# Rows of one field of every fourth tile loaded one by one by SP, in place of a Pool gather

**Trace summary.** One profiled execution on the slowest core, in us unless ns is written; L12 is line 12 of the kernel. 1 busy time (PEld: TensorE's weight loads), 2 busy tenths in 40 slices (PEclk: granted clock), 3 DMA queues, 4 the chain that ended last, 5 costly groups with the idle time before them and its releaser, 6 DMA issues.

```text
span 466.9 us, 13894 instructions
## 1 busy us (share of the span) xinstructions
PE 431.1 (92%) x5606; PEld 369.4 (79%) x5606; DVE 375.1 (80%) x635; ACT 243.0 (52%) x541; POOL 342.9 (73%) x363
## 2 busy tenths in 40 slices
PE   0659966999999999999999999999999999999997
PEld 0228855889898888989888798888979888898976
DVE  6995986598986898798977799877987979878732
ACT  1874845427283653718365272745627184562823
POOL 5775787777777777777777777777777777777772
PEclk9758987999999999999999999999999999999999
DMA  6796531111112111111101111121111111011110
GB/s 198 250 267 194 145 74 14 17 38 14 27 15 40 15 18 20 14 36 14 25 13 18 32 13 26 13 36 15 13 24 15 36 13 26 13 13 15 14 16 7
DMA packets 24343, 21.04 MB, mean 45 GB/s; under 512 B 8784, under 2 KB 23168, under 8 KB 24192
## 3 DMA queue, kind: packets, MB, share of 16 engines
q1 hardware_dynamic: 12608, 14.60, 10.5%
q0 software_dynamic: 11488, 6.09, 9.9%
q10 hardware_dynamic: 224, 0.03, 0.0%
HBM read 20.67 MB, written 0.02 MB: 44 GB/s over the span
## 4 chain that ended last, share of the span: by engine, by line
POOL 68%; issue 23%; PE 7%; DMA 1%; DVE 0%; ACT 0%; POOLq 0%; ACTq 0%; DVEq 0%
POOL rows L399 68%; PE pw L803 1%; PE pt L834 1%; PE pf L783 1%; PE pf L784 1%; PE pt L760 1%; DMA rows<-in_table,fslot 0%; PE pt L842 0%; DMA fbase<-in_field_base 0%; PE pf L874 0%; ACT xt L973 0%; PE pw L748 0%; DVE scaled L602 0%; PE pt L825 0%; PE pf L796 0%
## 5 line engine op out<-in xcount | busy, mean ns | idle before, releaser
L399 POOL DMA_INDIRECT rows<-in_table,fslot x359 | 342.7, 955 | 115.0 <-issue 111.7
L783 PE MATMUL pf<-own_high,q_hot 128*128 128x462 f32 x399 | 158.5, 397 | 2.3 <-DVE q_hot L564 2.3
L784 PE MATMUL pf<-own_rest,q_hot 128*128 128x462 f32 x399 | 149.7, 375 | 0.0
L928 ACT ACTIVATE weight<-pw 128x784 f32<-128x784 f32 x128 | 106.4, 866 | 35.5 <-PE pw L748 34.4
L834 PEld LDWEIGHTS pt<-xt,w_sb 128*128 128x128 f32 x840 | 97.8, 193 | 1.3
L834 PE MATMUL pt<-xt,w_sb 128*128 128x128 f32 x840 | 98.3, 277 | 0.0
L783 PEld LDWEIGHTS pf<-own_high,q_hot 128*128 128x128 f32 x399 | 75.9, 190 | 16.4 <-issue 5.4
L784 PEld LDWEIGHTS pf<-own_rest,q_hot 128*128 128x128 f32 x399 | 76.2, 191 | 7.7
L520 DVE TENSOR_TENSOR lo_hot<-lo,beside 128x2048 bf16<-128x2048 bf16 x64 | 77.6, 1212 | 0.0
L574 DVE SCALAR_TENSOR_TENSOR picked<-cand_of,ocand,pf 128x462 f32<-128x462 f32 x57 | 39.4, 691 | 36.1 <-PE pf L784 36.0
L936 ACT ACTIVATE title_sums<-pt 128x128 f32<-128x128 f32 x16 | 4.4, 276 | 109.6 <-PE pt L760 109.6
(11 more groups left out here) (125 smaller groups left out, 316.2 us busy)
## 6 DMA issues: line engine op xcount, KB each, us to landing
rows<-in_table,fslot POOLq DMA_INDIRECT x359, 2.4
piece<-in_own_table SPq DMA_DIRECT2D x10, 231.0 KB, 3.7
q_row<-q_rows SPq DMA_DIRECT2D x15, 128.0 KB
xt<-in_own_table SPq DMA_DIRECT2D x7, 231.0 KB, 3.9
w_sb<-in_w SPq DMA_DIRECT2D x1, 1536.0 KB
h<-in_own_table SPq DMA_DIRECT2D x6, 231.0 KB
weight<-in_video_t SPq DMA_DIRECT2D x1, 1024.0 KB
scaled<-in_own_table SPq DMA_DIRECT2D x4, 231.0 KB, 4.7
```

The lines of the kernel that those rows point to most:

```text
L399: pool.indirect_dma_start(out=rows[s][:, f, :], out_offset=None, in_=table, in_offset=bass.IndirectOffsetOnAxis(ap=fslot[s][:, f:f + 1], a ...
L783: nc.tensor.matmul(pcand, hot[:, j, :], own_high[k][:, j, :], start=(j == 0), stop=False)
L784: last = nc.tensor.matmul(pcand, hot[:, j, :], own_rest[k][:, j, :], start=False, stop=(j == JS - 1))
L928: nc.scalar.activation(weight[:, :, first_item:first_item + n * GI].rearrange("p h (n i) -> p i h n", i=GI), pw[:, 2 * half:2 * half + 2, ...
```

**Old kernel.**

- median of 3 runs: 467.01 us (466.84 to 467.41)
- the profiled execution: its own time, span: 468.68 us, 466.9 us
- TensorE busy: 431.1 us (92%)
- VectorE busy: 375.1 us (80%)
- Pool busy, in 359 gathers of 0.955 us: 342.7 us
- ScalarE busy: 243.0 us (52%)
- a gather, issue to landing (median): 2.4 us
- chain that ended last: Pool's gathers, "issue": 68%, 23% of the span

**Reference program.**

```python
emb = second_tables[f_idx, idx] * Xv[:, :, None]          # 2048 x 26 x 32
fm_first_order = first_tables[f_idx, idx] * Xv
sum_emb = sum(emb, axis=1)
fm_second_order = 0.5 * (sum_emb * sum_emb - sum(emb * emb, axis=1))
title_emb = sum(title_table[title_feature] * title_value[:, :, None], axis=1)
video_emb = video_feature @ video_W.T + video_b
deep_emb = concatenate([emb.reshape(B, F * E), title_emb, video_emb], axis=1)
x = relu(relu(deep_emb @ W1 + b1) @ W2 + b2)
total = sum(fm_first_order, axis=1) + sum(fm_second_order, axis=1) + sum(x, axis=1) + bias[0]
```

**Modification.** For tiles 5, 9 and 13, field 21 is not gathered by Pool. The row numbers of these three tiles come to the chip laid out along rows, are clamped in the prologue beside those of the four looked-up fields, and stay in SBUF. SP reads them eight at a time into registers and starts one load of one table row (132 bytes) for each item, 128 per tile, in four quarters of 32, one quarter behind each of the reloads of the four tiles ahead. ScalarE copies the 128 rows into the tile's buffer at the end of the tile before, and VectorE waits for that copy. The loops of Pool, VectorE and ScalarE now run over four tiles instead of two, and SP's loop is unrolled.

```diff
+SP_FIELD = G - 1
+SP_TILES = range(5, TILES - 2, 4)
+PER_TILE = P // 4
+HALF = P // 2
+AT_ONCE = 8
...
+def pooled_of(t):
+    return [f for f in range(G) if not (t in SP_TILES and f == SP_FIELD)]
...
# SP
+            def load_rows(n, quarter):
+                t = SP_TILES[n]
+                if quarter == 0:
+                    sp.wait_ge(sp_slots_ready, 1)
+                    if n > 0:
+                        sp.wait_ge(rows_taken, n)
+                own_field = table[SP_FIELD * V:(SP_FIELD + 1) * V, :]
+                for p in range(quarter * PER_TILE, (quarter + 1) * PER_TILE, AT_ONCE):
+                    _, slots = nc.values_load_multi_w_load_instructions(
+                        sp_slots[2 * n + p // HALF:2 * n + p // HALF + 1, p % HALF:p % HALF + AT_ONCE],
+                        engines=[mybir.EngineType.SP], min_val=0, max_val=V - 1,
+                        skip_runtime_bounds_check_because="the row's number is clamped when it is made")
+                    for i, slot in enumerate(slots):
+                        sp.dma_start(sp_rows[p + i:p + i + 1, :], own_field[bass.ds(slot, 1), :]
+                                     ).then_inc(sp_loaded, 16)
+
+            for t in range(TILES - 3):
+                reload_q(t + 3, 1 - t % 2)
+                if t % 2 == 0 and t // 2 + 2 < PAIRS:
+                    reload_words(t // 2 + 2)
+                if t > 0 and (t - 1) // 4 < len(SP_TILES):
+                    load_rows((t - 1) // 4, (t - 1) % 4)
...
# Pool
-            with pool.Fori(1, PAIRS - 1) as u:
-                for s in range(2):
-                    pool.wait_ge(index_ready, 2 * u + s + 1)
+            with pool.Fori(0, len(SP_TILES)) as v:
+                for n in range(4):
+                    pool.wait_ge(index_ready, 4 * v + n + 3)
                     pool.sem_inc(gathers_begun, 1)
-                    for f in range(G):
-                        gather(s, f, gathered[s])
+                    for f in pooled_of(n + 2):
+                        gather(n % 2, f, gathered[n % 2])
...
# VectorE
+                nc.vector.tensor_copy(sp_slots, own_row[NR:NS, 0:HALF]).then_inc(sp_slots_ready, 1)
...
-            with dve.Fori(1, PAIRS - 1) as u:
-                for s in range(2):
-                    tile(u, s)
+            with dve.Fori(0, len(SP_TILES)) as v:
+                for n in range(4):
+                    if n == 3:
+                        dve.wait_ge(rows_taken, v + 1)
+                    fewer = {1: 0, 3: 1}.get(n)
+                    tile(2 * v + n // 2 + 1, n % 2,
+                         None if fewer is None else v * 16 * (2 * G - 1) + 16 * (G * (n // 2 + 2) + extra_of(1) - fewer))
...
# ScalarE
+            def take_rows(t, rounds):
+                act.wait_ge(sp_loaded, P * 16 * rounds)
+                act.wait_ge(scaled_ready, t - 1)
+                nc.scalar.activation(rows[1][:, SP_FIELD, :], sp_rows[:], ACT.Copy).then_inc(rows_taken, 1)
...
-            with act.Fori(1, PAIRS - 1) as u:
-                for s in range(2):
-                    tile(u, s)
+            with act.Fori(0, len(SP_TILES)) as v:
+                for n in range(4):
+                    tile(2 * v + n // 2 + 1, n % 2)
+                    if n == 2:
+                        take_rows(4 * v + SP_TILES[0], v + 1)
```

More of the change, by code:

```diff
@@ L140, in build @@
         count16 = sb("count16", [Q, P], i16)
-        wneg = sb("wneg", [Q, WORDS])
         wsum = sb("wsum", [Q, WORDS])
@@ L147, in build @@
         wrest = [sb(f"wrest{k}", [Q, WORDS]) for k in range(PARTS - 1)]
+        wneg = wrest[PARTS - 2]
+        sp_rows = sb("sp_rows", [P, EA])
         counting = sb("counting", [Q, P], bf16)
@@ L173, in build @@
         NR = TILES * OWN
+        NS = NR + 2 * len(SP_TILES)
         early_rows = rows[1][:].rearrange("p f e -> p (f e)")
-        own_row = early_rows[0:NR, 0:P].bitcast(i32)
-        own_neg = early_rows[0:NR, P:2 * P]
+        own_row = early_rows[0:NS, 0:P].bitcast(i32)
+        own_neg = early_rows[0:NS, P:2 * P]
         own_w = early_rows[0:NR, 2 * P:3 * P].bitcast(i32)
         own_m = early_rows[0:NR, 3 * P:4 * P].bitcast(i32)
-        own_q = sb("own_q", [NR, P], f16)
+        own_rows_all = sb("own_rows_all", [NS, P], f16)
+        own_q = own_rows_all[0:NR, :]
+        sp_slots = own_rows_all[NR:NS, :].bitcast(i32)
         ident = sb("ident", [P, P])
@@ L285, in build @@
         gathers_begun = sem("gathers_begun")
+        sp_loaded = sem("sp_loaded")
+        rows_taken = sem("rows_taken")
+        sp_slots_ready = sem("sp_slots_ready")
         gathered = [sem(f"gathered{s}") for s in range(2)]
@@ L546, in own_rows @@
                 dve.wait_ge(q_step, 3)
-                nc.vector.tensor_scalar(own_w, own_row, LO_BITS, None, ALU.arith_shift_right).then_inc(q_step, 1)
+                nc.vector.tensor_copy(sp_slots, own_row[NR:NS, 0:HALF]).then_inc(sp_slots_ready, 1)
+                nc.vector.tensor_scalar(own_w, own_row[0:NR, :], LO_BITS, None, ALU.arith_shift_right).then_inc(q_step, 1)
                 dve.wait_ge(q_step, 4)
@@ L552, in own_rows @@
                 dve.wait_ge(q_step, 6)
-                nc.vector.scalar_tensor_tensor(own_q[:], own_w, float(-QS), own_row, ALU.mult,
+                nc.vector.scalar_tensor_tensor(own_q, own_w, float(-QS), own_row[0:NR, :], ALU.mult,
                                                ALU.add).then_inc(q_step, 1)
@@ L588, in second_bias, with extra_of, fields @@
                 nc.vector.tensor_tensor(h2[:], b2_sb[:], sums, ALU.add).then_inc(h2_biased, 1)
-            def fields(u, s, prepared):
+            def extra_of(s):
+                return sum(len(gathered_of(n)) - G for n in range(s, 2, 2))
+            def fields(u, s, prepared, arrived=None):
                 t = 2 * u + s
-                extra = sum(len(gathered_of(n)) - G for n in range(s, 2, 2))
-                dve.wait_ge(gathered[s], G * 16 * u + (G + extra) * 16)
+                dve.wait_ge(gathered[s], G * 16 * u + (G + extra_of(s)) * 16 if arrived is None else arrived)
                 if not isinstance(t, int) or t > 0:
@@ L669, in _, with tile @@
             nc.vector.tensor_copy(fvalue_p, fvalue[:, 0, :]).then_inc(value_moved, 1)
-            def tile(u, s):
+            def tile(u, s, arrived=None):
                 t = 2 * u + s
@@ L678, in split @@
                             subtract_high(n)
-                fields(u, s, prepared=True)
+                fields(u, s, prepared=True, arrived=arrived)
                 one_hots(u + s, 1 - s, [2])
@@ L1071, in _ @@
                     act.wait_ge(q_step, 7)
-                    act.dma_start(q_rows[0, :, :], own_q[:]).then_inc(q_written, 16)
+                    act.dma_start(q_rows[0, :, :], own_q).then_inc(q_written, 16)
                 for n in pieces:
@@ L1109 @@
     own[:, :V] = table[G:]
+    own_index = np.zeros((TILES * OWN + 2 * len(SP_TILES), P), np.int32)
+    own_index[:TILES * OWN] = np.asarray(r_Xi)[:, G:, 0].reshape(TILES, P, OWN).transpose(0, 2, 1).reshape(TILES * OWN, P)
+    own_index[TILES * OWN:, :HALF] = np.asarray(r_Xi)[:, SP_FIELD, 0].reshape(TILES, P)[list(SP_TILES)].reshape(-1, HALF)
     title = np.zeros((HI * P, E), np.float32)
@@ L1117 @@
         "own_table": c(own.reshape(OWN, CAND, JS, P, EA).transpose(3, 0, 2, 1, 4).reshape(P, OWN, JS, CW)),
-        "own_index": c(np.asarray(r_Xi)[:, G:, 0].reshape(TILES, P, OWN).transpose(0, 2, 1).reshape(TILES * OWN, P)),
+        "own_index": own_index,
         "title_table": c(title.reshape(HI, P, E).transpose(1, 0, 2)),
```

**Forecast.** It took Pool's unbroken gathers and a nearly full TensorE as the bound, with late SP rows stopping three tiles: 467.0 + 32 (3 x 10.6) - 2 = 497 us, range 474 to 514.

**Effect.** Slower: a run takes 6.7% more time than it did.

The median went from 467.16 us to 497.71 us: slower, ratio 1.067 (95% interval 1.0624 to 1.0716). The profiled span went from 466.9 to 496.0 us, by 29.1 us; the profiled run of the kernel before took 468.68 us, 1.5 us more than its median. Most of the difference is in the step into tiles 5, 9 and 13. A step here is the time from one tile's multiply on VectorE to the next tile's.

The account below looks back on a forecast made before the run.

Parts of the forecast that it names:

- What a row and a read cost SP: On SP, a load starts 0.44 us after the one before, 32 rows take 14 us; four register reads, estimated 1 us each.
- How late the rows are: Before tiles 5, 9 and 13: last rows there at 331.7, VectorE wants them at 321.1, about 10.6 us late each time.
- Nothing behind can give this back: Behind each of three stops, no lost time is won back, so the loss is 3 x 10.6 = 32 us.
- What three gathers are worth: On Pool, three gathers fewer take 3.8 us off its chain, but at most 2.5 us off the end, TensorE being nearly full.
- VectorE's wait for the last gather: In the steady tiles, VectorE waits about 1.8 us per tile for Pool's last gather, 19.9 us in 11 waits.
- TensorE's own wait for the scaled rows: Behind VectorE, TensorE waits at most 0.6 us per tile, 2.5 us in seven waits, so it has almost no slack.
- The way to a faster kernel: On SP, single rows issue in under 0.17 us, 32 fit into 7.4 us, nothing waits: 464.8 us; chance of faster 0.18.
- ScalarE's place in the wait: ScalarE waits for the late rows ahead of its weight copies, so TensorE stops with it; no separate size given.

**Why the prediction was right, and where its terms were off.**

**The main cause.** The kernel became slower, 467.16 to 497.71 us, because the last 32 of the 128 single rows of a tile are issued too late. SP may begin them only behind the reload of the row numbers in the tile just before the one that needs them. They take 17.3 us of SP, the last one lands 1.2 to 1.4 us after it was started, and the copy that needs them is due after about 8 us of that. So VectorE stood still 11.4, 11.3 and 10.1 us ahead of three tiles, 32.9 us together, and TensorE with it. With every quarter of the loads one tile earlier and all else as it was, the kernel took 465.41 us where the kernel before took 468.68 on that chip. With eight rows moved from the last quarter to the first it took 487.62 us.

**What a row and a read cost SP: right.** The prediction took 0.44 us per row from the spacing of two ordinary loads, and 1 us for each read of eight row numbers into registers, as an estimate without a row behind it. The trace shows 0.42 us from row to row. A read held SP 0.68 to 0.94 us, and a group of eight rows with its read takes about 4.3 us. The Trainium skill, page "DMA: Bandwidth & Descriptors", section "Latency and other measured facts", gives about 0.6 us as the least that such a register load takes; the reads here lie above that.

**How late the rows are: right, with errors that cancel in part.** Two times were forecast, counted from the end of the word loads that stand ahead of the last quarter: the rows would be there after 20 us, and VectorE would want them after 9.4 us, a hold-up of 10.6 us. For tile 9 the rows were there after 18.5 us (292.85 to 311.31). The landing was over-sized: it took 1.2 us behind the last issue, not 2. The copy and its handing over to VectorE, 0.6 us, were left out. And VectorE wanted the rows after 7.8 us already: its multiply was due 27.0 us after the one before it instead of 27.4, and the word loads ended 19.2 us into that step instead of 18.0. So the hold-up was 18.5 + 0.6 - 7.8 = 11.3 us. Tile 13 has no word loads ahead of its last quarter, which the prediction counted three times: SP began it 18.3 us into the step, 0.9 us sooner than for tile 9, and the hold-up was 10.1 us.

**"Nothing behind can give this back": wrong in part.** The prediction held that no time is won back behind a stop. VectorE's waits for gathers had been up to 2.2 us per tile. Behind a stop Pool is ahead, and from the second step on tiles follow each other after 27.0 to 27.1 us instead of 27.4. These rows are VectorE's multiply in tiles 6, 7 and 8 of the changed kernel, with no wait before them:

```profile
219.51 1.02 DVE L641 TENSOR_TENSOR scaled<-rows,beside 128x832 f32<-128x832 f32 x1
246.63 1.02 DVE L641 TENSOR_TENSOR scaled<-rows,beside 128x832 f32<-128x832 f32 x1
273.65 1.02 DVE L641 TENSOR_TENSOR scaled<-rows,beside 128x832 f32<-128x832 f32 x1
```

**The sum, by the trace.** The three steps into the tiles with late rows are 36.7, 38.3 and 37.1 us where they were 27.4, 27.4 and 27.3: 30.0 us more. These are VectorE's multiplies in tiles 8 and 9 of the kernel before, and that of tile 9 of the changed kernel, where tile 8's is the last row above:

```profile
266.27 1.02 DVE L602 TENSOR_TENSOR scaled<-rows,beside 128x832 f32<-128x832 f32 x1 [2.21 <-DMA rows<-in_table,fslot]
293.68 1.02 DVE L602 TENSOR_TENSOR scaled<-rows,beside 128x832 f32<-128x832 f32 x1 [2.06 <-DMA rows<-in_table,fslot]
...
311.95 1.02 DVE L641 TENSOR_TENSOR scaled<-rows,beside 128x832 f32<-128x832 f32 x1 [11.32 <-ACT rows L1017]
```

The start up to tile 4 is 1.4 us shorter, the steps from tile 5 to 8 and from 9 to 12 are 0.6 and 1.1 us shorter, the last step is 0.6 and the end behind it 1.6 us longer. Together that is 29.1 us, the difference of the spans, 496.0 - 466.9. The forecast had 3 x 10.6 = 32 us of loss and 2 us back. That it came within 1 us of the measured median is in part luck, as some of its terms were too large and others too small or left out.

**What three gathers are worth: under-sized.** The prediction gave them at most 2.5 of the 3.8 us that they take of Pool's time, because TensorE looked full. With the gathers left out and nothing in their place, the kernel took 465.41 us for 468.68, so they brought 3.3 us, as much as with the loads in time. TensorE was busy for 27.0 to 27.5 us in steps of about 27.4, but steps of 27.0 behind a stop show that about 0.4 us per tile could be won; over four tiles that is more than the 1.27 us of one gather. VectorE's wait for the last gather was the better sign. (TensorE's own wait for the scaled rows, read as up to 0.6 us per tile, is 0.5 us at its longest in the row.)

**The way to a faster kernel: mis-stated.** It named a row that issues in under 0.17 us, so that 32 rows and a landing of 2 us fit into 7.4 us. It left out the four reads, which by its own estimate take 4 us and would leave 0.04 us per row. A row took 0.42 us, so this way was further off than it was put.

**ScalarE's place in the wait: of no weight.** The prediction held that TensorE stops because ScalarE stands in the wait for the rows, ahead of its weight copies. TensorE does wait for those copies, 32.3 us in all. But with the copy of the rows moved to VectorE and ScalarE free, the kernel took 498.79 us: TensorE then waits for the late multiply instead, 27.0 us in three waits. The late rows make the stop either way.

**Not in the sum: TensorE's clock.** TensorE sat idle for 9.4, 9.4 and 8.2 us in the three stops. In such a stop the granted clock fell to 0.50, its lower level of 1.2 GHz. The Trainium skill, page "TensorE: Matmul & The Clock Gate", section "What's actually happening", names 1.2 GHz as the clock of an idle array; the trace agrees. The seven transposes behind the multiply took 1.75 us where they took 0.98 in the kernel before; the first row is of the kernel before, the second of the changed one:

```profile
294.87 0.98 PE L825 MATMUL pt<-ident,scaled 128*128 128x128 f32 x7 [0.29 <-DVE weighted L604]
...
314.02 1.75 PE L869 MATMUL pt<-ident,scaled 128*128 128x128 f32 x7
```

The step behind a stop was 27.73, 27.42 and 27.88 us for about 27.0 undisturbed, so another 0.4 to 0.9 us each. This step also holds a wait of TensorE for a late weight copy, 0.64 us. With the copy of the rows on VectorE there is no such wait, and the steps were still 27.80, 27.58 and 28.04 us; there the lower clock is the cause that is left.

**What to carry to other kernels.**

Work spread over several steps to fit in an idle queue is only as early as its last part: put the time at which that part may begin, plus its issue and landing, against the moment of its first use, and move the whole by a step if it doesn't fit. Here the same loads made the kernel 30.6 us slower when the last of them began in the step before the use, and cost nothing that shows one step earlier. And before you free an engine that waits in the wrong place, look at who waits for the same thing behind it: its successor may stop just as long.

**What the runs showed of the hardware.**

- Single-row loads on SP go out every 0.42 us, though each shows only 0.23 us of its own, and loads of 64 KB went out at much the same pace (0.44 us apart in the kernel before). On SP a row of 132 bytes is no cheaper to start than a large load.
- 384 such loads beside Pool's gathers and the other transfers slowed nothing that could be measured: 465.41 us with them in time, 465.41 us without them.
- Products done ahead of a stop brought nothing in one run: the copy of the rows moved to VectorE let TensorE do them before it went idle, and it then idled as long (9.31 us for 9.35). The clock then rose later against the work: 0.77 was granted in the 10.9 us from the transposes on, against 0.88, and the first layer took 6.96 instead of 6.41 us.
